# Cross-attention in one core: side work at other steps, the FFN's norm begun in the attention, q and k projected in halves

## What was changed

The projections of q and k are cut into halves of 256 columns, at h 5 to 9, 11, 13 and 14; the split of k comes at h 9 and that of q at h 15 (7 and 9 before). The load of the next context and the copies of the first group of maxima stand first in each batch's list of SyncE. The inverse deviations of the later tiles move from ahead of the steps to step -6. Normalizing moves to h 0 and its split to h 1. Statistics for the FFN's norm move to the last steps; all but the last two tiles are finished in the attention, the last two in the FFN behind its first tiles. Steps behind a turn of results also use the spread order on TensorE.

```diff
-        V_AT, QUADS_AT, OUT_AT, QK_AT = (0, 1), (10, 2), 3, {5: (1, 0), 6: (1, 1), 7: (0, 0), 8: (0, 1)}
-        SRC_AT, NORM_AT, TGT_AT, K_HI_AT, Q_HI_AT = 3, 4, 5, 7, 9
-        K_FIRST, STATS_AT = (1, 0), (5, 6)
+        V_AT, QUADS_AT, OUT_AT = (0, 1), (10, 2), 3
+        QK_FIRST = {8: (1, 0, None), 9: (1, 1, None), 10: (0, 0, None), 11: (0, 1, None)}
+        QK_AT = {5: (1, 0, 0), 6: (1, 0, 1), 7: (1, 1, 0), 8: (1, 1, 1), 9: (0, 0, 0), 11: (0, 0, 1), 13: (0, 1, 0), 14: (0, 1, 1)}
+        SRC_AT, NORM_AT, TGT_AT, K_HI_AT, Q_HI_AT = 3, 0, 1, 7, 9
+        K_FIRST, INVERSE_AT = (1, 0), 6 - LEAD
...
+        def last_qk(b, n):
+            return place["qk", b, n, 1, 1 if b > 1 else None] + 1
...
             def load_ctx(b):
                 if b:
                     sp.wait_ge(src_lo_done, b)
-                    sp.wait_ge(taken, max(place["qk", b - 1, n, 1] for n in range(2)) + 1)
+                    sp.wait_ge(taken, max(last_qk(b - 1, n) for n in range(2)))
...
             for b in range(-1, B - 1):
                 if b + 3 < B:
                     load_ctx(b + 3)
                 for tl in range(TC):
-                    if tl == (0 if b < 0 or b + 2 == B else 2):
+                    if tl == 0:
                         place_maxima(b + 1, 0)
                     if b + 2 < B:
                         stack_heads(b + 2, tl)
                 place_maxima(b + 1, 1)
...
             split_qk(0, 1)
-            stack_rows(act, 0, 1, 0)
+            stack_rows(act, 0, 1, 0, ("hi",))
             split_qk(0, 0)
+            stack_rows(act, 0, 1, 0, ("lo",))
...
-                    if h == K_HI_AT + 3 * (b < 0):
+                    if h == (10 if b < 0 else 9):
                         split_qk(b + 2, 1)
-                    if h == Q_HI_AT + 3 * (b < 0):
+                    if h == (12 if b < 0 else 15):
                         split_qk(b + 2, 0)
+            act.wait_ge(next_aggr_done, EARLY)
+            act.activation(following_norm.std[:, 0:EARLY], following_norm.meanvar[:, 0:EARLY, 1], ACT.Sqrt, bias=eps[:, :]).then_inc(next_std_done, 1)
...
-            inverse_deviations(2, range(2 * CC, TILES))
             for step in STEPS:
                 for i in range(2):
                     if has_maxima(step):
                         take_max(step + LEAD, i)
+                if step == INVERSE_AT:
+                    inverse_deviations(2, range(2 * CC, TILES))
...
-                spread = has_maxima(step) and has_scores(step - 1) and extra[0] in ("v", "qk", "quads", "out")
+                behind = extra_of(step - 1) or ("none",)
+                spread = has_maxima(step) and has_scores(step - 1) and (extra[0] in ("v", "qk", "quads", "out") or behind[0] in ("quads", "out"))
...
-                ln.rstd_vector(dve, residual)
+                if experts:
+                    ln.statistics(dve, residual)
+                    ln.invert(dve)
                 ln.norm(dve, residual, 0, 0)
                 ln.norm(dve, residual, 1, 1)
+                if not experts:
+                    ln.statistics(dve, residual)
```

More of the change, by code:

```diff
@@ L25 @@
 EPS = 1e-5
+EARLY = TILES - CC
 HEADS = 16
@@ L83, in norm_aggregate, with attention @@
         dve.bn_aggr(meanvar[:, t, :], stats[:, t, :]).then_inc(aggr_done, 1)
-def attention(nc, residual, a, dram, next_stats):
+def attention(nc, residual, a, dram, following_norm):
     with ExitStack() as ctx:
@@ L131, in attention @@
         small_landed, ctx_landed = sem("small_landed"), sem("ctx_landed")
-        next_stats_done = sem("next_stats_done")
+        next_stats_done, next_aggr_done, next_std_done = sem("next_stats_done"), sem("next_aggr_done"), sem("next_std_done")
         const_ready, w_hi_done, w_lo_done = sem("const_ready"), sem("w_hi_done"), sem("w_lo_done")
@@ L168, in extra_of @@
                 return "v", b + 1, V_AT.index(h)
-            later = 3 if b < 0 else 0
-            if h - later in QK_AT and b + 2 < B:
-                return "qk", b + 2, *QK_AT[h - later]
+            table = QK_FIRST if b < 0 else QK_AT
+            if h in table and b + 2 < B:
+                return "qk", b + 2, *table[h]
             if h == QUADS_AT[0] and 0 <= b < B:
@@ L186, in attention @@
             for oc in range(CC):
-                place["qk", 0, n, oc] = len(place)
+                place["qk", 0, n, oc, None] = len(place)
         for half in range(2):
@@ L204, in unit_banks, with stack_rows @@
             return score_ps[:, 0:2, :] if unit in late else ring[:, place[unit] % UNITS, :, :]
-        def stack_rows(eng, b, n, tl):
+        def last_qk(b, n):
+            return place["qk", b, n, 1, 1 if b > 1 else None] + 1
+        def stack_rows(eng, b, n, tl, kinds=("hi", "lo")):
             parts = ((0, "hi"), (2, "hi"), (1, "lo")) if n == 0 else ((0, "hi"), (1, "hi"), (2, "lo"))
@@ L210, in stack_rows @@
             for k, part in parts:
+                if part not in kinds:
+                    continue
                 if part == "lo":
@@ L304, in _, with low_src, low_tgt @@
             pool.wait_ge(small_landed, 16 * 5)
-            for b in range(B):
+            def low_src(b):
                 pool.wait_ge(src_hi_done, b + 1)
                 pool.tensor_tensor(src_lo[:, :, :], ctx_raw[:, :, :], src_hi[:, :, :].bitcast(F32), ALU.subtract).then_inc(src_lo_done, 1)
+            def low_tgt(b):
+                pool.wait_ge(tgt_hi_done, b + 1)
+                pool.tensor_tensor(tgt_lo[:, :, :], normed[:, :, :], tgt_hi[:, :, :].bitcast(F32), ALU.subtract).then_inc(tgt_lo_done, 1)
+            for b in range(B):
+                if b > 1:
+                    low_tgt(b)
+                low_src(b)
+                if b == 1:
+                    low_tgt(b)
                 if b:
-                    pool.wait_ge(tgt_hi_done, b + 1)
-                    pool.tensor_tensor(tgt_lo[:, :, :], normed[:, :, :], tgt_hi[:, :, :].bitcast(F32), ALU.subtract).then_inc(tgt_lo_done, 1)
                     pool.wait_ge(taken, place["v", b - 1, 1] + 1)
@@ L349, in split_tgt @@
                 if b:
-                    act.wait_ge(taken, place["qk", b - 1, 0, 1] + 1)
+                    act.wait_ge(taken, last_qk(b - 1, 0))
                 act.activation(tgt_hi[:, :, :], normed[:, :, :], ACT.Copy).then_inc(tgt_hi_done, 1)
@@ L356, in split_qk @@
                         act.wait_ge(stacked[(b - 1) % 2][tl], 192 * ((b - 1) // 2 + 1))
-                act.wait_ge(taken, place["qk", b, n, 1] + 1)
+                act.wait_ge(taken, last_qk(b, n))
                 act.activation(qk_hi[:, n, :, :], qk[:, n, :, :], ACT.Copy).then_inc(qkh_done[n], 1)
@@ L429, in inverse_deviations, with take_qk @@
                 dve.scalar_tensor_tensor(shift[:, cols], meanvar[:, cols, 0], -1.0, rstd[:, cols], ALU.mult, ALU.mult).then_inc(shift_done, 1)
-            def take_qk(b, n, oc):
+            def take_qk(b, n, oc, part=None):
+                cols = slice(0, T) if part is None else slice(part * T // 2, (part + 1) * T // 2)
                 dve.wait_ge(ctx_landed, 32 * (b + 1))
@@ L435, in take_qk @@
                     dve.wait_ge(qkl_done[n], b)
-                dve.wait_ge(full, place["qk", b, n, oc] + 1)
-                dve.scalar_tensor_tensor(qk[:, n, oc, :], unit_banks(("qk", b, n, oc))[:, 0, :], bias[:, n, oc:oc + 1],
-                                         mask_all[:, :], ALU.add, ALU.mult).then_inc(taken, 1)
+                dve.wait_ge(full, place["qk", b, n, oc, part] + 1)
+                dve.scalar_tensor_tensor(qk[:, n, oc, cols], unit_banks(("qk", b, n, oc, part))[:, 0, cols], bias[:, n, oc:oc + 1],
+                                         mask_all[:, cols], ALU.add, ALU.mult).then_inc(taken, 1)
             def take_v(b, half):
@@ L489, in take_out, with statistics @@
                 dve.tensor_tensor(tiles, unit_banks(("out", b)), tiles, ALU.add).then_inc(taken, 1)
-            def statistics(b, tiles):
+            def statistics(b):
                 dve.wait_ge(taken, place["out", b] + 1)
-                for t in tiles:
-                    dve.bn_stats(next_stats[:, t, :], residual[:, t, :]).then_inc(next_stats_done, 1)
+                for t in range(CC * b, CC * (b + 1)):
+                    dve.bn_stats(following_norm.stats[:, t, :], residual[:, t, :]).then_inc(next_stats_done, 1)
             def norms(n, tiles):
@@ L539, in _ @@
                 if extra[0] == "qk":
-                    take_qk(extra[1], extra[2], extra[3])
+                    take_qk(extra[1], extra[2], extra[3], extra[4])
                 if extra[0] == "turn":
@@ L546, in _ @@
                     take_out(extra[1])
[L547 to L553, removed]
+                if LATE < step <= LATE + B - 1:
+                    statistics(step - LATE - 1)
+                if step == LATE + B:
+                    dve.wait_ge(next_stats_done, EARLY)
+                    for t in range(EARLY):
```

(56 more changed lines are left out.)

## The program it belongs to

```python
x = x + xattn(layernorm(x), ctx, mask, mask, Wq, bq, Wk, bk, Wv, bv)  # the part changed
x = x + ffn(layernorm(x), w_gate, w_up, w_down)                       # its norm is touched
x = x + long_convolution(layernorm(x), ...)
x = x + mixture_of_experts(layernorm(x), ...)

# xattn, 8 batches, 256 channels as 16 heads of 16, 512 positions
q = Wq @ target + bq;  k = Wk @ source + bk;  v = Wv @ source + bv
dot = (q.T @ k) / 4, masked;  out = softmax(dot) @ v
```

## The kernel as it stood

| what | us |
|---|---|
| median time | 2120.47 |
| profiled execution, its own time | 2119.25 |
| its span | 2117.5 |
| attention, from the span's start to the first instruction of the FFN | 542.1 |
| TensorE busy in the 47 us from 301 to 348 | 40.66 |
| one batch (results turned at h 10: reciprocals at 305.42 and 366.58) | 61.2 |
| a step with a whole projection of q (356.37 to 360.30) | 3.9 |
| a step with a projection of v (327.76 to 331.73) | 4.0 |
| a step with no side work (360.30 to 362.96) | 2.7 |
| six matmuls of 128x512 for q (358.70 to 360.30) | 1.6 |
| twelve matmuls of 128x256 for v (330.13 to 331.73) | 1.6 |
| VectorE taking a whole projection | 0.75 |

### Profiler output for the unedited kernel

How to read it: one execution, slowest core, us unless ns; L and a number is a source line. 1 busy time by engine, 2 the same in 40 slices (tenths; PEclk the granted TensorE clock), 3 DMA queues, 4 the chain that set the end, 5 groups by cost and what they waited for, 6 DMA issues and landing times. The chain is left out here.

```text
span 2117.5 us, 28038 instructions
## 1 busy us (share of the span) xinstructions
PE 1925.9 (91%) x10181; PEld 1442.2 (68%) x10182; DVE 1084.5 (51%) x1634; ACT 773.7 (37%) x1332; POOL 444.8 (21%) x381
## 2 busy tenths in 40 slices
PE   3788898899699999999989999994999999999996
PEld 2333343333478888888877888784789998898875
DVE  5777887785432323223336555655443444444342
ACT  2366776678321212112113333331433333332331
POOL 3112222200000000000006777771020220220111
PEclk7799999999789999999998999997999999999998
DMA  7343333330110100100117889983351433442431
GB/s 196 67 88 67 65 72 65 58 57 2 60 60 0 60 0 0 59 0 0 40 44 194 241 234 239 241 228 101 117 139 68 121 85 124 134 133 78 118 95 21
DMA packets 90738, 199.49 MB, mean 94 GB/s; under 512 B 16648, under 2 KB 26984, under 8 KB 90632
## 3 DMA queue, kind: packets, MB, share of 16 engines
q1 hardware_dynamic: 80088, 176.88, 30.1%
q0 software_dynamic: 8960, 18.89, 4.8%
q10 hardware_dynamic: 1584, 2.36, 0.6%
HBM read 151.14 MB, written 23.33 MB: 82 GB/s over the span
## 5 line engine op out<-in xcount | busy, mean ns | idle before, releaser
L456 DVE TENSOR_REDUCE a_maxima<-a_ring 128x2 f32<-128x1024 f32 x256 | 304.1, 1219 | 55.6 <-PE a_ring L604 55.6
L369 ACT ACTIVATE a_weights<-a_score_ps 128x512 f32<-128x512 f32 x468 | 254.2, 595 | 135.7 <-PE a_score_ps L632 130.3
L1645 PE MATMUL c_y<-c_toeplitz,c_kv_hi 128*128 128x512 f32 (+2 forms) x768 | 215.1, 361 | 0.7 <-ACT c_v_t L1441 0.7
L986 DVE TENSOR_TENSOR f_inter<-f_silu,f_gu_ps 128x512 f32<-128x512 f32 x64 | 44.0, 687 | 319.9 <-ACT f_silu L902 319.9
L2086 DVE TENSOR_TENSOR e_inter<-e_silu,e_unit 128x320 f32<-128x320 f32 (+1 forms) x88 | 50.8, 578 | 262.4 <-PE e_unit L2149 241.4
L902 ACT ACTIVATE f_silu<-f_gu_ps 128x512 f32<-128x512 f32 x64 | 38.3, 598 | 378.1 <-PE f_gu_ps L1028 378.1
L2009 POOL DMA_INDIRECT out<-e_y,r_add_rows x40 | 64.7, 1617 | 503.1 <-DVE e_y L2103 494.3
L2149 PE MATMUL e_unit<-e_x_hi,e_gu_hi 128*128 (+1 forms) x704 | 158.7, 347 | 8.1 <-issue 7.1
L1645 PEld LDWEIGHTS c_y<-c_toeplitz,c_kv_hi 128*128 128x128 f32 x768 | 136.4, 191 | 34.6 <-DVE c_prod L1555 11.7
L2149 PE MATMUL e_unit<-e_x_lo,e_gu_hi 128*128 (+1 forms) x704 | 158.4, 347 | 0.0
L2149 PE MATMUL e_unit<-e_x_hi,e_gu_lo 128*128 (+1 forms) x704 | 158.3, 347 | 0.0
(11 more groups left out here) (273 smaller groups left out, 3574.6 us busy)
## 6 DMA issues: line engine op xcount, KB each, us to landing
r_raw<-in_experts SPq DMA_DIRECT2D x64, 768.0 KB, 4.4
r_raw<-in_ctx_heads SPq DMA_DIRECT2D x128, 256.0 KB, 5.6
c_toeplitz<-k_split SPq DMA_DIRECT2D x32, 512.0 KB, 7.8
f_raw<-in_ffn SPq DMA_DIRECT2D x16, 768.0 KB, 6.6
a_ctx_raw<-in_ctx SPq DMA_DIRECT2D x8, 512.0 KB, 3.6
a_stack0q<-a_qk_hi SPq DMA_DIRECT2D x64, 64.0 KB, 2.3
a_stack1k<-a_qk_hi SPq DMA_DIRECT2D x64, 64.0 KB, 2.3
a_stack1q<-a_qk_hi SPq DMA_DIRECT2D x64, 64.0 KB, 2.3
```

Source lines behind the costliest of these rows:

```text
L369: act.activation(weights[:, step % 2, 2 * u + half, :], score_ps[:, (2 * pair + half) % BANKS, :], ACT.Exp, scale=SCALE).then_inc(exp_done, 1)
L456: dve.tensor_reduce(maxima[:, h // 8, :, h % 8 // 2, tc], unit_banks(("max", m, i)), AX.X, ALU.max).then_inc(taken, 1)
L986: dve.tensor_tensor(inter[:, par, :], silu[:, par, :], gu_ps[:, bank(g, t, m), 1, :], ALU.mult).then_inc(mult_done, 1)
L1645: pe.matmul(y[:, mc * P:T], products[:, h % 2, mc, cols], toeplitz[:, slot, part, 0:T - mc * P], start=(mc == k == 0), stop=False)
```

## Expected

TensorE's order of work was taken to set a batch's pace, with stalls for late copies of the turned maxima. 2120 - 11 (prologue) - 4 (seam) + 15 (five periods) + 7 (batch 6) = 2127, taken as 2128 us; range 2106 to 2142.

## On the chip

Slower: a run takes 1.9% more time than it did.

The change made the kernel slower: 2162.92 us median (2159.86 to 2165.99, four runs) against 2121.84 us, a ratio of 1.0189 with a 95% interval of 1.0175 to 1.0204: clear of no change, about 2%. The profiled execution's span is 2162.7 us against 2117.5 us, so 45.2 us more.

| stretch | before, us | after, us | difference |
|---|---|---|---|
| start to the first final scores (step 0) | 80.19 | 70.14 | -10.0 |
| step 0 to the reciprocal of batch 0 at h 10 | 43.3 | 45.4 | +2.1 |
| five batches, h 10 of batch 0 to h 10 of batch 5 | 304.5 | 348.4 | +43.8 |
| h 10 of batch 5 to h 10 of batch 6 | 50.6 | 61.7 | +11.2 |
| from there to the end of the last residual add | 60.9 | 60.7 | -0.2 |

What follows compares the result with a forecast made beforehand.

Steps and rivals of the forecast that it cites:

- the length of a batch: Attention batches: each takes 63 to 64.5 us where it took 61.2; five such periods cost about 15 us.
- the stretch from h 8 through h 14: End part of each batch: forecast at 22 us, added to about 40 us before it.
- The upper figure of the forecast: Batch length of 64.5 us, the case with slow matmuls after a stall.
- a step with a half: Batch steps on TensorE: a half takes about 0.8 us, so such a step needs about 3.15 us.
- The list, from the load to the scores of h 8: SyncE's copies, from h 14's end to h 8: about 40 us, where TensorE would want 31.
- The stall at h 0: Start of each batch: TensorE stalls some 3 us, as before the change.
- The one at h 8: Mid-batch: TensorE newly stalls 7 us, because SyncE's list begins with a load waiting for q's last half at h 14.
- The passage into batch 6: Passage into batch 6, where q is also late: costs 7 us.
- The prologue: Before the first scores: inverse deviations moved to step -6 no longer hold the maxima; 11 us gained.
- the seam to the FFN: From aggregation to the FFN's first normalized tile: 3.2 us and the last statistics go; 4 us gained.
- a way to come out faster: SyncE's list drains faster or the stall hides in longer steps: batch 59 us, about 2095 us; chance of faster 0.23.
- halves are good on TensorE alone: Batches, TensorE alone: a half takes about 0.8 us, and h 0 to 8 could take 28 us.

## Review

### Why the prediction was right in direction and wrong in size

Here h is the number of a step in its batch of 16, SyncE's list is the order in which it starts its copies, and a half is the projection of 256 of the 512 columns of q or k. The forecast was 2128 us, 8 us slower than before, within 2106 to 2142; 2162.9 us were measured, 41 us slower.

- The main cause, stated outright: the copies of the second group of maxima stood behind 48 head copies in SyncE's list, and the halves let that list start only when the last half of q was taken at h 14. The scores of h 8 waited 4.1 to 7.4 us for them in six of the batches (5.6 to 5.8 in four of these), and in the batch shown the next eight us ran mostly at half clock (0.53 on average from 382.53 to 390.90). Moving only those four copies a batch ahead of the last tile of head copies brought the changed kernel from 2162.9 to 2109.3 us, from a ratio of 1.0189 to 0.9926. The forecast named this stall and this reason.
- The step that failed is the length of a batch: 63 to 64.5 us were forecast, 70.2 were measured on average over four. Five periods cost 43.8 us, not 15. That is 29 of the 38 us by which the traces' difference of 45.2 us exceeds the forecast's sum of 7 (11 and 4 us gained, 15 and 7 lost).
- The mis-sized term in it is the stretch from h 8 through h 14: 22 us forecast, 27.0 measured (382.53 to 409.54). About 3 us of it are the steps of h 8 and h 9 at half clock, behind the stall: 5.75 and 4.22 us, where they took 3.59 and 3.49 at full clock. The upper figure of the forecast allowed 1.5 us for slow matmuls. The other 2 us are the steps themselves: with the list mended in three places (both groups of maxima and the first mask rows moved up), without a stall and at a clock of 1.00, the same steps took 24.1 us. There a step with a half took 3.3 to 3.7 us, not 3.15; its six matmuls took 0.92 us (391.58 to 392.50 in the changed kernel), not 0.8.
- The list, from the load to the scores of h 8, was forecast at about 40 us: it took 41.6 us (340.96 to 382.53). With the 27.0 us and the 0.9 us from the end of h 14 to the load this makes the 69.5 us of the batch shown; the forecast's own parts, 40 and 22 us, add up to 62 and not to 63. The stall at h 0 was forecast as 3 us, unchanged: 3.0 us in the batch shown. The one at h 8 was forecast as 7 us: 5.6.
- The passage into batch 6 (from h 10 of batch 5 to h 10 of batch 6) was forecast to cost 7 us more: it cost 11.2 us more, with a stall of 7.4 us and the slow steps behind it.
- The prologue was forecast at 11 us gained and the seam to the FFN at 4: they gave 10.0 and 4.6 us.
- The forecast named a way to come out faster: that the list drains faster than its rows, or that the stall hides in longer steps. The list did not drain faster. The stall did not hide either: with the list mended in three places the kernel with the same halves took 2079.6 us, a batch 56.4 us.
- That halves are good on TensorE alone is not shown. Six matmuls of 256 columns took 0.92 us and six of 512 took 1.6, so two halves cost 0.24 us more than a whole and the four projections of a batch about 1 us. Over four batches TensorE was busy 217.0 us with halves and the mended list, at a clock of 1.00, and 212.7 us with whole projections and the rest of the change kept, at 0.99. With halves and the mended list a batch is 4.4 us shorter than the 60.8 us of the kernel before, but that comes with less idle time (8.6 against 28.9 us over four batches), and the runs do not separate what the halves, the list and the other moved work have in that. Whether whole projections with an equally free list would be better was not measured.

### What to carry to other kernels

A queue's program order is a schedule: when a producer moves later, look up what stands behind its copies in the list, and which engine waits for those. Price a stall with the matmuls behind it: over four batches here 33 us of extra idle time brought 22 us of slow matmuls. And when one entry of a late list is moved up, expect the next entry to be the limit; the gain comes when the last of them is off the path.

### What the runs showed of the hardware that was not expected

- SyncE's list is paced by the starts, not by the transfers: twelve head copies take about 7.6 us to start, 0.63 us each, while one lands 2.3 us after its start (median in the kernel before). From 344.4 to 378.8 us in the changed kernel 48 starts, with their mask rows, take about 34 us, the DMA engines are busy 0.58 of it, and that time was what the scores waited for. The Trainium skill, "DMA: Bandwidth & Descriptors", section "Issuing engines are not separate DMA queues", says that starting DMAs on several engines saves only the sequencer's time to start them, "usually small relative to the DMA itself". Here one start is about a quarter of the 2.3 us, but 48 of them in one list add up. In the steps of the attention no run started head copies from a second engine.
- The clock after stalls: over four batches it was 0.88 in the changed kernel, 0.94 with only the stall at h 8 taken away, and 1.00 with no waits for copies, for the same 1428 matmuls.
